# A recurrent scan with a routed and a shared network: the first norm's sums move to ScalarE, the group search is rewritten, and PE's order changes around one down projection

## The chip, the cores and the metric

The kernel runs on one core of a Trainium2 chip. The time is the device time of one launch in microseconds. Three runs of the kernel before gave 1134.12, 1133.47 and 1133.78 us, with a median of 1133.78 us.

## The reference

What is computed, for x of 8 x 256 x 512, a context of the same shape, and 64 experts:

```python
def wkv(decay, first, k, v):            # along the 256 tokens of each sequence, per channel
    w, u = -exp(decay), first
    aa, bb, pp = 0, 0, -1e38
    for t in range(256):
        q  = max(pp, u + k[t]); e1 = exp(pp - q); e2 = exp(u + k[t] - q)
        y[t] = (e1 * aa + e2 * v[t]) / (e1 * bb + e2)
        q2 = max(pp + w, k[t]); e1b = exp(pp + w - q2); e2b = exp(k[t] - q2)
        aa, bb, pp = e1b * aa + e2b * v[t], e1b * bb + e2b, q2
    return y

x = x + wkv(decay, first, layernorm(x), context)
h = layernorm(x)                        # 2048 tokens
scores = softmax(h @ gate.T)            # 64 experts in 8 groups of 8
keep   = the 3 groups with the largest maximum; w, i = top_k(scores inside them, 6)
# an expert takes at most 192 tokens; a choice beyond them goes to its slot 191
routed = sum over the 6 choices of w * (silu(g_e) * u_e) @ Wd[e].T,  g_e, u_e = tok @ Wg[e].T, tok @ Wu[e].T   # Wg, Wu: 352 x 512
shared = (silu(h @ Sg.T) * (h @ Su.T)) @ Sd.T        # Sg, Su: 704 x 512
x = x + routed + shared
```

Both `layernorm` have no scale or shift and eps 1e-5. Every product of matrices but the gate's is made of three products (high times high, high times low, low times high part).

## The kernel before, in words

The program has a front part, an expert part and an end. Each engine has its own list of instructions, written out by hand with semaphores; nothing is reordered, so the order of the calls in the code is the order on the engine.

**The front part** is one `step(i)` for each of the 8 sequences, on every engine (`front_steps`: steps written out at both ends, a loop between). A step holds three sequences at once: the scan of sequence i, the gate and the routing of i-1 and its shared network, and the last pieces of i-2. It also prepares the keys of i+1. The first norm of sequence i+1 runs so: VectorE (DVE) takes `bn_stats` of the two 128-token tiles and aggregates them (`aggregate`, `stat1`); GpSimd (POOL) makes from mean and variance the row values `rstd1` and `shift1` in four small instructions (`norm`, L462 to L467); ScalarE (ACT) normalises into the tile `kn` (`normalise`, L637); PE turns `kn` (`transpose_in`, L1371, 8 transposes); ACT copies the turned keys into `kb` (`evac_k`, L597). The tile `kn` serves a second time in each step, as `hx`, for the second norm.

For the group search, DVE takes the maximum of each group of 8 experts, compares all 8 maxima of a token with all 8 (`group_compare`, L947 and L948), breaks ties with a triangle of ones, adds, counts, and keeps groups that fewer than 3 others beat.

On PE a step is, in order: `up(j, 0)` and `up(j, 1)` of the shared network (24 products each, L1384), `down(j-1, 1)` (18 products, L1399), an overflow transpose and 12 slot products, the turn of `kn`, `up(j, 2)`, the turn of the scan's result `e1` (L1449), which DVE then subtracts from `xall` (L1126), `up` 3 to 5, the second norm's turn, the gate's products (L1461), and `down(j, 0)`. `j` is i-1. Before each `up(j, m)` PE waits for DVE's product m-2 (`hid_done`).

On ACT the step opens with two exponentials of the scan (L667, L670), the softmax's exponentials (L644), `token_numbers` (four instructions, L653 and L654), the exponential of the denominator (L679), one copy of a down projection (`take_y`, L622), then `normalise` for `kn`, a logarithm and an exponential (L689, L691), a table load (L693) and the shared network's Silu (L606).

**The expert part** (from about 376 us) takes 64 experts in 32 pairs. For each, weights are loaded by SP, split into high and low parts by ACT and DVE, token rows are gathered by POOL's indirect DMAs (L547), turned by PE (`bring_x`, L1510), multiplied (`gate_up_a` L1520, `gate_up_b` L1533, `down_rows` L1562), and added to `y_rows` in HBM by POOL's indirect DMAs (L561). Two front pieces are left when it begins: `down(7, 0)` and `down(7, 1)`.

**The end**: after the last additions SP reads back the 64 extra rows that hold each expert's last slot into `last_out` (L402), reads back all of `y_rows` (8 DMAs, L404), PE spreads the extra rows to the tokens that overflowed (16 products, L1601), DVE adds (L1360), and SP writes the output (8 DMAs, L408).

## Time and profile before

| quantity | value |
|---|---|
| median of three runs | 1133.78 us |
| the profiled execution's own time | 1132.72 us |
| its span | 1131.1 us |
| PE busy, share of the span | 1013.2 us, 90% |
| DVE busy | 901.7 us, 80% |
| ACT busy | 733.1 us, 65% |
| POOL busy | 550.6 us, 49% |
| mean DMA rate | 205 GB/s |

The profiled execution is 1.62 us longer than its span. The chain that ended last gives 68% of the span to PE, 13% to DVE, 7% to time in which an engine waited for nothing that the profile shows, 5% to POOL and 4% to ACT. A busy share of 90% for PE doesn't say that PE is the limit everywhere: the span has three parts with limits of their own, and the share has to be read in each of them. The row with the granted clock matters too: 1.00 is 2.4 GHz, 0.50 is 1.2 GHz.

### The profile page before, as it was taken

How to read it: one execution, taken by the hardware profiler on the slowest of the kernel's cores; microseconds unless marked ns; L12 is line 12 of the kernel's file. 1: busy time of each engine (PE TensorE's matmuls, PEld its weight loads, DVE VectorE, ACT ScalarE, POOL GpSimd, SP SyncE). 2: the span in 40 equal slices, each digit the busy share in tenths (PEclk: the TensorE clock that was granted, in tenths of full speed). 3: DMA queues.
4: the chain of work that ended last, by engine and by line, in shares of the span. 5: the costliest groups of instructions: out<-in, count | busy, mean ns of one | idle time of the engine just before them, and what ended most of it. 6: DMA issues, size and time to landing. Idle time of an engine off the chain costs nothing.

```text
span 1131.1 us, 19552 instructions
## 1 busy us (share of the span) xinstructions
PE 1013.2 (90%) x6055; PEld 921.3 (81%) x6055; DVE 901.7 (80%) x1428; ACT 733.1 (65%) x1147; POOL 550.6 (49%) x623
## 2 busy tenths in 40 slices
PE   0478889889988799999999999999999999999955
PEld 0367787778777699999999999999999999999942
DVE  6889999999965568887887888788788878878733
ACT  2636556564643468877777787777778778877720
POOL 5544454544223325455455546554754655556340
PEclk9988898899899899999999999999999999999997
DMA  8113323222233769999999999999999999998638
GB/s 299 58 39 84 87 67 84 76 78 56 66 101 134 255 209 263 278 267 275 272 271 278 265 277 270 272 273 270 275 268 270 273 275 270 276 276 265 135 60 314
DMA packets 85052, 231.42 MB, mean 205 GB/s; under 512 B 11424, under 2 KB 11552, under 8 KB 84896
## 3 DMA queue, kind: packets, MB, share of 16 engines
q1 hardware_dynamic: 58688, 168.85, 44.9%
q0 software_dynamic: 26336, 62.23, 25.5%
q8 instruction: 15, 0.25, 0.1%
q14 instruction: 13, 0.11, 0.0%
HBM read 188.22 MB, written 39.67 MB: 201 GB/s over the span
## 4 chain that ended last, share of the span: by engine, by line
PE 68%; DVE 13%; issue 7%; POOL 5%; ACT 4%; DMA 1%; DVEq 0%; POOLq 0%; SPq 0%; ACTq 0%
PE bank L1520 22%; PE bank L1533 15%; PE bank L1562 11%; PE bank L1564 8%; PE bank L1510 2%; PE bank L1384 2%; POOL rstd L465 2%; DVE pp L1058 2%; PE bank L1601 1%; PE bank L1399 1%; PE bank L1542 1%; PE bank L1511 1%; POOL nmean L462 1%; DVE e2b L1061 1%; DVE d L1063 1%
## 5 line engine op out<-in xcount | busy, mean ns | idle before, releaser
L561 POOL DMA_INDIRECT y_rows<-rows,si x128 | 224.0, 1750 | 288.6 <-issue 192.2
L1520 PE MATMUL bank<-whi_gu,xp 128*128 128x352 f32 x1024 | 263.0, 329 | 0.0
L1192 DVE TENSOR_TENSOR wlo_gu<-raw_gu,whi_gu 128x1408 fp32r<-128x1408 f32 x126 | 203.8, 1618 | 31.4 <-ACT whi_gu L737 31.4
L1520 PEld LDWEIGHTS bank<-whi_gu,xp 128*128 128x128 f32 x1024 | 182.0, 190 | 0.0
L737 ACT ACTIVATE whi_gu<-raw_gu 128x1408 fp32r<-128x1408 f32 x126 | 170.2, 1377 | 0.8
L1533 PE MATMUL bank<-whi_gu,xp 128*128 128x352 f32 x512 | 165.6, 326 | 3.0 <-DVE xp L1270 3.0
L1520 PE MATMUL bank<-wlo_gu,xp 128*128 128x352 f32 x512 | 165.8, 324 | 0.0
L1533 PE MATMUL bank<-wlo_gu,xp 128*128 128x352 f32 x512 | 165.3, 324 | 0.0
L1562 PE MATMUL bank<-whi_d,hp 128*128 128x512 f32 (+1 forms) x384 | 155.8, 406 | 2.1 <-DVE rows L1308 2.1
L547 POOL DMA_INDIRECT xg<-hx_rows,gi x96 | 103.7, 1080 | 49.8 <-POOL gi L543 28.1
L1384 PE MATMUL bank<-hT_hi,sgu_hi 128*128 128x256 f32 x352 | 105.3, 299 | 11.0 <-DVE th L882 10.4
L1292 DVE SCALAR_TENSOR_TENSOR xall<-xall,wcol,bank 128x352 f32<-128x352 f32 x64 | 37.1, 580 | 83.1 <-ACT xall L769 83.1
L1384 PE MATMUL bank<-hT_lo,sgu_hi 128*128 128x256 f32 x352 | 101.5, 288 | 0.0
L1384 PE MATMUL bank<-hT_hi,sgu_lo 128*128 128x256 f32 x352 | 101.4, 288 | 0.0
L1533 PEld LDWEIGHTS bank<-whi_gu,xp 128*128 128x128 f32 x512 | 96.9, 189 | 4.7 <-DVE xp L1270 3.2
L1533 PEld LDWEIGHTS bank<-wlo_gu,xp 128*128 128x128 f32 x512 | 97.0, 189 | 1.4
L1520 PEld LDWEIGHTS bank<-wlo_gu,xp 128*128 128x128 f32 x512 | 97.4, 190 | 0.0
L480 POOL TENSOR_TENSOR shid_lo<-th,shid_hi 128x256 fp32r<-128x256 f32 (+1 forms) x46 | 42.7, 930 | 100.3 <-ACT shid_hi L614 100.3
L769 ACT ACTIVATE xall<-bank 128x352 f32<-128x352 f32 x64 | 29.8, 465 | 86.8 <-PE bank L1520 86.8
L1562 PEld LDWEIGHTS bank<-whi_d,hp 128*128 128x128 f32 (+1 forms) x384 | 72.2, 188 | 16.3 <-issue 2.5
L1384 PEld LDWEIGHTS bank<-hT_hi,sgu_hi 128*128 128x128 f32 x352 | 69.6, 198 | 16.6 <-DVE th L882 13.1
L1262 DVE TENSOR_TENSOR wlo_d<-raw_d,whi_d 128x1024 fp32r<-128x1024 f32 x64 | 77.7, 1214 | 0.8 <-ACT whi_d L745 0.8
(220 smaller groups left out, 2506.0 us busy)
## 6 DMA issues: line engine op xcount, KB each, us to landing
raw_gu<-in_wgu SPq DMA_DIRECT2D x126, 704.0 KB, 5.6
raw_d<-in_wd SPq DMA_DIRECT2D x64, 512.0 KB, 4.3
raw_d<-in_wd SPq DMA_DIRECT2D x64, 192.0 KB, 5.4
xall<-in_x SPq DMA_DIRECT2D x8, 512.0 KB, 4.2
v<-in_ctxv SPq DMA_DIRECT2D x8, 512.0 KB, 3.7
xall<-in_ctxt POOLq DMA_DIRECT2D x8, 512.0 KB, 5.6
hx_rows<-kn SPq DMA_DIRECT2D x8, 512.0 KB, 2.8
y_rows<-xall SPq DMA_DIRECT2D x8, 512.0 KB, 3.7
```

Source lines behind the costliest of these rows:

```text
L480: nc.gpsimd.tensor_tensor(shid_lo[at, m, :], th[at, m, :], shid_hi[at, m, :].bitcast(F32), ALU.subtract).then_inc(S["split_done"], 1)
L547: pool.indirect_dma_start(out=xg[s][:, h, :], out_offset=None, in_=hx_dram[:, :], in_offset=bass.IndirectOffsetOnAxis(ap=gi[s][h][:, :], a ...
L561: pool.indirect_dma_start(out=y_dram[:, :], out_offset=bass.IndirectOffsetOnAxis(ap=si[s][h][:, :], axis=0), in_=from_rows, in_offset=None ...
L737: nc.scalar.activation(whi_gu[s][:, n * k:n * (k + 1), :], raw_of(e, s)[:, n * k:n * (k + 1), :], ACT.Copy).then_inc(S["whi_gu_done"], 1)
L1192: V.tensor_tensor(wlo_gu[s][:, n * k:n * (k + 1), :], raw_of(e, s)[:, n * k:n * (k + 1), :], whi_gu[s][:, n * k:n * (k + 1), :].bitcast(F3 ...
L1262: V.tensor_tensor(wlo_d[s][:, 0:2, :], raw_d[s][:, 0:2, :], whi_d[s][:, 0:2, :].bitcast(F32), ALU.subtract)
L1292: V.scalar_tensor_tensor(hid[s], sil[0], wcol[of][:, s:s + 1], GA[:, 1, 0:M], ALU.mult, ALU.mult).then_inc(S["hida_done"], 1)
L1384: r = mm(UP[m % 2][:, q * SEQ:(q + 1) * SEQ], a[:, k, c:c + P], z[:, k, :], start=(k == 0 and n == 0), stop=(k == DC - 1 and n == 2))
L1520: r = mm(GA[:, q, 0:M], part_a(xp[of], P, k, s, half), w[s][:, k, q * M:(q + 1) * M], start=(k == 0 and n == 0), stop=(k == DC - 1 and n = ...
L1533: r = mm(GB[:, h, 0:M], part_b(xp[of], P, k, s), w[s][:, k, h * M:(h + 1) * M], start=(k == 0 and n == 0), stop=(k == DC - 1 and n == 1))
L1562: mm(RA[:, :], part_a(hp, w, c, s, half), wt[s][0:w, c, :], start=(c == 0 and n == 0), stop=(c == len(MC) - 1 and n == 2))
L1564: r = mm(RB[:, :], part_b(hp, w, c, s), wt[s][0:w, c, :], start=(c == 0 and n == 0), stop=(c == len(MC) - 1 and n == 1))
```

## The change

Seven edits in one:

1. **First norm on ACT.** For sequences 1 to 7 the `bn_stats` and the aggregation leave DVE. ACT takes a copy of each tile with a sum (`first_sums`, after the scan's second exponential), POOL makes the negative mean (`nmean1`), ACT takes the squares about the mean with a sum (`first_squares`, after `token_numbers`), and POOL makes `ve`, `rstd1` and `shift1` (`norm_first`). Both ACT functions write their unused output into `kn`, so the wait for `h_out` moves ahead of them.
2. **Group search.** Two `max` (8 sorted values per token), a copy that replaces the last five by values never met, and two `match_replace` that wait for each other, in place of five instructions.
3. **Order on PE.** The turn of `kn` now stands ahead of `down(j-1, 1)`.
4. **Order on ACT.** `take_y(i-2, 1)` and the overflow copy move from ahead of `silu(i-1, 1)` to behind `split(i-1, 0)`.
5. **Start of the expert part.** `down(7, 1)` moves behind both halves of `bring_x(0, ...)`, and DVE's `take_y(7, 1)` behind `x_low`; the first `gate_up_a` waits for it (`y_last`).
6. **The last rows.** SP reads 62 of the 64 extra rows once expert 61 has been added, and takes the last two from the tile `rows` on the chip; only the read of `y_rows` waits for the last additions.
7. **A memset.** DVE clears `last_out` ahead of the last low part of the down weights instead of behind it.

The core of the diff:

```diff
@@ -396,10 +398,16 @@
             load_d_next(EXP - 1, 1)
-            sp.wait_ge(S["added"], 32 * EXP)
+            sp.wait_ge(S["added"], 32 * (EXP - 2))
             sp.wait_ge(S["last_zero"], 1)
             for t in range(NT):
-                sp.dma_start(last_out[t * EXP:(t + 1) * EXP, t, :], y_dram[LAST_ROW:DUMP_ROW, :]).then_inc(S["fin_last"], 16)
+                sp.dma_start(last_out[t * EXP:(t + 1) * EXP - 2, t, :], y_dram[LAST_ROW:DUMP_ROW - 2, :]).then_inc(S["fin_last"], 16)
+            for s in range(2):
+                sp.wait_ge(S["rows_done"], EXP - 1 + s)
+                for t in range(NT):
+                    n = (t + 1) * EXP - 2 + s
+                    sp.dma_start(last_out[n:n + 1, t, :], rows[1][(s + 1) * SB - 1:(s + 1) * SB, 2, :]).then_inc(S["fin_last"], 16)
+            sp.wait_ge(S["added"], 32 * EXP)
             for b in range(BATCH):
                 sp.dma_start(xall[:, NT * b:NT * (b + 1), :],
                              y_dram[b * SEQ:(b + 1) * SEQ, :].rearrange("(t p) d -> p t d", p=P)).then_inc(y_back[b], 16)
...
@@ -461,12 +466,25 @@
             norm(mv1, rstd1, shift1, "stat1", "rstd1_ready", 0, 0)
+
+            def norm_first(n, k):
+
+                pool.wait_ge(S["xsum_ready"], n)
+                hold(pool)
+                nc.gpsimd.tensor_scalar(nmean1[:, :], xsum[:, :], -1.0 / D, None, ALU.mult).then_inc(S["nmean1_ready"], 1)
+                pool.wait_ge(S["xsq_ready"], n)
+                hold(pool)
+                nc.gpsimd.tensor_scalar(ve[:, :], xsq[:, :], 1.0 / D, EPS, ALU.mult, ALU.add).then_inc(S["pool_step"], 1)
+                pool.wait_ge(S["pool_step"], 8 + 2 * k + 1)
+                nc.gpsimd.tensor_tensor(rstd1[:, :], ve[:, :], mhalf[:, :], ALU.pow).then_inc(S["pool_step"], 1)
+                pool.wait_ge(S["pool_step"], 8 + 2 * k + 2)
+                nc.gpsimd.tensor_tensor(shift1[:, :], nmean1[:, :], rstd1[:, :], ALU.mult).then_inc(S["rstd1_ready"], 1)
...
                 for t in range(NT):
                     c = nc.scalar.activation(to[:, t, :], xall[:, bass.ds(NT * n + t, 1), :].rearrange("p a d -> p (a d)"),
                                              ACT.Identity, bias=shift[:, t:t + 1], scale=rstd[:, t:t + 1])
                 c.then_inc(S[ready], 1)
+
+            def first_sums(n):
+
+                act.wait_ge(S["x_in"], 16 * (n + 1))
+                hold(act)
+                for t in range(NT):
+                    c = nc.scalar.activation(kn[:, t, :], xall[:, bass.ds(NT * n + t, 1), :].rearrange("p a d -> p (a d)"),
+                                             ACT.Copy, accum_out=xsum[:, t:t + 1])
+                c.then_inc(S["xsum_ready"], 1)
+
+            def first_squares(n):
+                act.wait_ge(S["nmean1_ready"], n)
+                hold(act)
+                for t in range(NT):
+                    c = nc.scalar.activation(kn[:, t, :], xall[:, bass.ds(NT * n + t, 1), :].rearrange("p a d -> p (a d)"),
+                                             ACT.Square, bias=nmean1[:, t:t + 1], accum_out=xsq[:, t:t + 1])
+                c.then_inc(S["xsq_ready"], 1)
             def softmax_exp(j):
@@ -668,11 +704,18 @@
                 c.then_inc(S["decay_ready"], 1)
                 act.wait_ge(S["d2_ready"], i + 1)
                 nc.scalar.activation(e2b[:, :, 1:PAD], e2b[:, :, 1:PAD], ACT.Exp).then_inc(S["inject_ready"], 1)
+                if not last:
+                    if any_yet(16 * i):
+                        act.wait_ge(S["h_out"], 16 * i)
+                    act.wait_ge(S["k_tr"], i + 1)
+                    first_sums(i + 1)
                 if some:
                     softmax_exp(i - 1)
                 if has_two_before(i):
                     token_numbers(i - 2)
+                if not last:
+                    first_squares(i + 1)
...
@@ -680,8 +723,6 @@
                 if has_two_before(i):
                     take_y(i - 2, 0)
                 if not last:
-                    if any_yet(16 * i):
-                        act.wait_ge(S["h_out"], 16 * i)
                     normalise(i + 1, kn, rstd1, shift1, "rstd1_ready", "kn_ready")
@@ -694,9 +735,6 @@
                     silu(i - 1, 0)
                 if not last:
                     evac_k(i + 1)
-                if has_two_before(i):
-                    take_y(i - 2, 1)
@@ -704,6 +742,9 @@
                     for m in range(1, 5):
                         silu(i - 1, m)
                         split(i - 1, m - 1)
+                        if m == 1 and has_two_before(i):
+                            take_y(i - 2, 1)
+                            overflow(i - 2)
                 if any_yet(16 * i):
                     act.wait_ge(S["h_out"], 16 * i)
...
@@ -939,29 +980,31 @@
             def group_maxima(j):
                 dve.wait_ge(S["route_step"], ROUTE_STEPS * j + 2)
-                V.tensor_reduce(gm[:, :, :], groups(ex), AX.X, ALU.max).then_inc(S["route_step"], 1)
-
-            def group_compare(j):
+                V.tensor_reduce(gm[:, :, 0:GROUPS], groups(ex), AX.X, ALU.max).then_inc(S["route_step"], 1)
+
+            def group_order(j):
                 dve.wait_ge(S["route_step"], ROUTE_STEPS * j + 3)
-                V.tensor_tensor(ggt[:], each(gm[:, :, :], GROUPS), own(gm, GROUPS), ALU.is_gt)
-                V.tensor_tensor(geq[:], each(gm[:, :, :], GROUPS), own(gm, GROUPS), ALU.is_equal).then_inc(S["route_step"], 1)
-
-            def group_ties(j):
+                hold(dve)
+                for t in range(NT):
+                    r = V.max(g8[:, t, :], gm[:, t, 0:GROUPS])
+                r.then_inc(S["route_step"], 1)
+
+            def group_bounds(j):
                 dve.wait_ge(S["route_step"], ROUTE_STEPS * j + 4)
-                V.tensor_tensor(geq[:], geq[:], tri[:, :, :].unsqueeze(1).to_broadcast([P, NT, GROUPS, GROUPS]), ALU.mult).then_inc(S["route_step"], 1)
-
-            def group_beaten(j):
-                dve.wait_ge(S["route_step"], ROUTE_STEPS * j + 5)
-                V.tensor_tensor(ggt[:], ggt[:], geq[:], ALU.add).then_inc(S["route_step"], 1)
-
-            def group_count(j):
-                dve.wait_ge(S["route_step"], ROUTE_STEPS * j + 6)
-                V.tensor_reduce(gcnt[:, :, :], ggt[:], AX.X, ALU.add).then_inc(S["route_step"], 1)
+                V.tensor_copy(g8[:, :, TOPG:GROUPS], gm[:, :, GROUPS:2 * GROUPS - TOPG]).then_inc(S["route_step"], 1)
+
+            def group_taken(j):
+
+                for t in range(NT):
+                    dve.wait_ge(S["route_step"], ROUTE_STEPS * j + 5 + t)
+                    hold(dve)
+                    V.match_replace(out=gleft[:, t, :], in_to_replace=g8[:, t, :], in_values=gm[:, t, :],
+                                    imm_value=-8.0).then_inc(S["route_step"], 1)
             def group_keep(j):
                 dve.wait_ge(S["route_step"], ROUTE_STEPS * j + 7)
-                V.tensor_scalar(gcnt[:, :, :], gcnt[:, :, :], float(TOPG), None, ALU.is_lt).then_inc(S["route_step"], 1)
+                V.tensor_scalar(gcnt[:, :, :], gleft[:, :, 0:GROUPS], -7.0, None, ALU.is_lt).then_inc(S["route_step"], 1)
             def kept_scores(j):
                 dve.wait_ge(S["route_step"], ROUTE_STEPS * j + 8)
...
@@ -1071,14 +1114,7 @@
                     h_low(i - 1)
                 if isinstance(i, int) and i == 1:
                     shared_down_low()
-                if not last:
-                    dve.wait_ge(S["x_in"], 16 * (i + 2))
-                    hold(dve)
-                    bn_stats(i + 1, 0)
-                    bn_stats(i + 1, 1).then_inc(S["stats_step"], 1)
                 route(row_maximum)
-                if not last:
-                    aggregate(mv1, "stat1", 2 * i + 2)
...
             take_y(BATCH - 1, 0)
-            take_y(BATCH - 1, 1)
             x_low(0, 0, 0)
             x_low(0, 0, 1)
+            take_y(BATCH - 1, 1)
             dve.wait_ge(S["y_half"], 16 * 4)
@@ -1347,8 +1383,8 @@
             hidden_a(EXP - 1, PAIRS - 1, 1, 1)
             hidden_low_first(PAIRS - 1)
             hidden_low_rest(PAIRS - 1)
+            V.memset(last_out, 0.0).then_inc(S["last_zero"], 1)
             wlod(EXP - 1, 1)
-            V.memset(last_out, 0.0).then_inc(S["last_zero"], 1)
             sum_rows(EXP - 2, 0, 1)
             sum_rows(EXP - 1, 1, 1)
@@ -1433,13 +1469,13 @@
                 if some:
                     up(j, 0)
                     up(j, 1)
+                if not last:
+                    pe.wait_ge(S["kn_ready"], i + 2)
+                    transpose_in(kn, "k_tr")
                 if has_two_before(i):
                     down(j - 1, 1)
                     overflow(j - 1)
                     slots(j - 1)
-                if not last:
-                    pe.wait_ge(S["kn_ready"], i + 2)
-                    transpose_in(kn, "k_tr")
                 if some:
                     up(j, 2)
@@ -1491,7 +1527,6 @@
             for m in range(4, 6):
                 up(j, m)
             down(j, 0)
-            down(j, 1)
@@ -1514,6 +1549,8 @@
             def gate_up_a(e, s, of):
                 if any_yet(e):
                     pe.wait_ge(S["hida_done"], e)
+                else:
+                    pe.wait_ge(S["y_last"], 2 * NT)
                 for q in range(2):
                     for k in range(DC):
@@ -1567,6 +1604,7 @@
             pe.wait_ge(S["tables_ready"], 1)
             bring_x(0, 0, 0)
             bring_x(0, 0, 1)
+            down(BATCH - 1, 1)
             def pair(q, s):
                 some, last = not (isinstance(q, int) and q == 0), is_last_pair(q)
@@ -1594,7 +1632,7 @@
             down_rows(EXP - 1, PAIRS - 1, 1)
-            pe.wait_ge(S["fin_last"], 16 * NT)
+            pe.wait_ge(S["fin_last"], 16 * 3 * NT)
```

PE, in the loop's step, before: the end of `down(j-1, 1)` (L1399), the overflow transpose, the slot products, the turn of the keys, `up(j, 2)`.

```order
L1399 MATMUL bank<-sd_lo,shid_hi 128x512
L1399 MATMUL bank<-sd_hi,shid_lo 128x512
L1418 MATMUL bank<-ident,ovf 128x128 [waits ovf_ready]
L1422 REGISTER_ALU
L1426 MATMUL bank<-slot1h,val1h 128x192 [waits val_done,onehot_ready]
L1426 MATMUL bank<-slot1h,val1h 128x192 x11
L1441 REGISTER_ALU
L1371 MATMUL bank<-ident,kn 128x128 [waits kn_ready]
L1371 MATMUL bank<-ident,kn 128x128 x7
L1379 REGISTER_ALU
L1384 MATMUL bank<-hT_hi,sgu_hi 128x256 [waits hid_done]
```

PE at the same place now: the end of `up(j, 1)` (L1420), the turn of the keys (L1407), and the start of `down(j-1, 1)` (L1435).

```order
L1420 MATMUL bank<-hT_lo,sgu_hi 128x256
L1420 MATMUL bank<-hT_hi,sgu_lo 128x256
L1473 REGISTER_ALU
L1407 MATMUL bank<-ident,kn 128x128 [waits kn_ready]
L1407 MATMUL bank<-ident,kn 128x128 x7
L1432 ISA
L1435 MATMUL bank<-sd_hi,shid_hi 128x512 [waits y_copied]
L1435 MATMUL bank<-sd_lo,shid_hi 128x512
L1435 MATMUL bank<-sd_hi,shid_lo 128x512
```

The turn of the keys, with its wait for `kn_ready`, now stands ahead of 18 products, one transpose and 12 slot products, which stood ahead of it.

ACT, in the loop's step, before: the scan's second exponential (L670), then the softmax's (L644).

```order
L670 ACTIVATE e2b<-e2b 128x4x256 [waits d2_ready]
L644 ACTIVATE ex,ssum<-bank,nmx 128x64 [waits mx_ready]
L644 ACTIVATE ex,ssum<-bank,nmx 128x64
L649 ISA
L653 ACTIVATE val1h<-eq,pid 128x6x64 [waits tab_done,route_step]
```

ACT at the same place now:

```order
L706 ACTIVATE e2b<-e2b 128x4x256 [waits d2_ready]
L709 REGISTER_ALU
L662 ISA [waits k_tr,h_out]
L665 ISA [waits x_in]
L665 ACTIVATE kn,xsum<-xall 128x512
L665 ISA
L665 ACTIVATE kn,xsum<-xall 128x512
L680 ACTIVATE ex,ssum<-bank,nmx 128x64 [waits mx_ready]
L680 ACTIVATE ex,ssum<-bank,nmx 128x64
```

Two instructions over a tile each, with the waits for `k_tr`, `h_out` and `x_in`, now stand between them. The squares stand further down, between the token numbers (L690) and the denominator's exponential (L722):

```order
L690 ACTIVATE val1h<-eq,tileno 128x6x64
L673 ACTIVATE kn,xsq<-xall,nmean 128x512 [waits nmean1_ready]
L673 ACTIVATE kn,xsq<-xall,nmean 128x512
L722 ACTIVATE e<-d 128x1024 [waits y_tr,d3_ready]
L639 REGISTER_ALU [waits zero_out,down_done]
L640 ACTIVATE zrow<-bank 128x512 [waits y_evac]
L656 ACTIVATE kn<-xall,shift,rstd 128x512 [waits rstd1_ready]
L656 ACTIVATE kn<-xall,shift,rstd 128x512
```

The wait for `h_out` that stood directly ahead of `kn` has moved to the first of these places, and everything that follows on ACT stands behind `nmean1_ready` now.

SP, at the end of the program, before:

```order
L386 DMA raw_d<-in_wd 128x2x512 [waits wlo_d_done]
L387 DMA raw_d<-in_wd 96x512
L402 DMA raw_d<-y_rows 64x512 [waits last_zero,added]
L402 DMA raw_d<-y_rows 64x512
L404 DMA xall<-y_rows 128x2x512 x8
L408 DMA out<-xall 128x2x512 [waits fin_add] x8
```

SP at the same place now:

```order
L388 DMA raw_d<-in_wd 128x2x512 [waits wlo_d_done]
L389 DMA raw_d<-in_wd 96x512
L404 DMA raw_d<-y_rows 62x512 [waits last_zero,added]
L404 DMA raw_d<-y_rows 62x512
L409 DMA raw_d<-rows 1x16x32 [waits rows_done]
L409 DMA raw_d<-rows 1x16x32
L409 DMA raw_d<-rows 1x16x32 [waits rows_done]
L409 DMA raw_d<-rows 1x16x32
L412 DMA xall<-y_rows 128x2x512 [waits added]
L412 DMA xall<-y_rows 128x2x512 x7
```

The reads into `last_out` (raw_d) no longer stand behind the wait for the last addition, which is now that of the reads into `xall`.

## Rows read from the trace of the kernel before

**Rows 1.** Windows: start:end, length, busy us (x) per engine, clock, DMA share, GB/s
```profile
400.00:1080.00 680.00, 680.00 (x4036) 636.62 (x4036) 553.12 (x707) 524.51 (x766) 369.13 (x418) 1.00 0.91 263
```

**Rows 2.** DVE timeline, one step: start, us, engine, line, operation, [idle before <-releaser]
```profile
197.33 1.29 DVE L1126 TENSOR_TENSOR xall<-xall,bank 128x512 f32 x2 [0.78 <-PE bank L1449]
...
217.20 1.27 DVE L868 BATCH_NORM_STATS2 st<-xall 128x6 f32 x2
...
218.62 0.25 DVE L874 BATCH_NORM_AGGREGATE mv<-st 128x2 f32<-128x6 f32 x2
...
222.21 2.30 DVE L1091 TENSOR_TENSOR_SCAN aa<-e1b,e2bv 128x1028 f32<-128x1028 f32 x1
...
224.60 1.22 DVE L1098 TENSOR_TENSOR e<-e,bb 128x1024 f32<-128x1024 f32 x1
...
228.54 0.29 DVE L947 TENSOR_TENSOR ggt<-gm 128x128 f32<-128x128 f32 x1
...
231.31 0.42 DVE L882 TENSOR_TENSOR th<-th,bank 128x256 f32<-128x256 f32 x1 [0.76 <-ACT th L606]
...
237.20 1.29 DVE L1126 TENSOR_TENSOR xall<-xall,bank 128x512 f32 x2 [0.78 <-PE bank L1449]
```

**Rows 3.** POOL timeline, same step: the first norm's row steps
```profile
218.96 2.08 POOL L462 TENSOR_TENSOR nmean<-mv,mone 128x2 f32<-128x2 f32 x1 [5.44 <-DVE mv L874]
...
222.31 2.71 POOL L465 TENSOR_TENSOR rstd<-ve,mhalf 128x2 f32<-128x2 f32 x1
225.09 0.79 POOL L467 TENSOR_TENSOR shift<-nmean,rstd 128x2 f32<-128x2 f32 x1
```

**Rows 4.** ACT timeline, same step, and the second step's keys
```profile
218.70 0.31 ACT L644 ACTIVATE ex<-bank,nmx 128x64 f32<-128x64 f32 x1 [3.22 <-DVE nmx L930]
...
221.32 1.05 ACT L679 ACTIVATE e<-d 128x1024 f32<-128x1024 f32 x1
...
226.02 1.52 ACT L637 ACTIVATE kn<-xall,shift,rstd 128x512 f32 x2 [3.16 <-POOL shift L467]
...
66.67 1.52 ACT L637 ACTIVATE kn<-xall,shift,rstd 128x512 f32<-128x512 f32 x2 [5.62 <-POOL shift L467]
```

**Rows 5.** PE timeline, same step
```profile
224.96 0.40 PE L1399 MATMUL bank<-sd_hi,shid_hi 128*128 128x512 f32 x1
...
230.53 1.04 PE L1371 MATMUL bank<-ident,kn 128*128 128x128 f32 x8
231.78 0.39 PE L1384 MATMUL bank<-hT_hi,sgu_hi 128*128 128x256 f32 x1 [0.21 <-DVE th L882]
...
234.64 0.28 PE L1384 MATMUL bank<-hT_hi,sgu_lo 128*128 128x256 f32 x1
235.88 1.09 PE L1449 MATMUL bank<-ident,e 128*128 128x128 f32 x8 [0.96 <-DVE e L1118]
```

**Rows 6.** PE timeline at 360 us, and the window from there
```profile
360.54 0.79 PE L1399 MATMUL bank<-sd_hi,shid_hi 128*128 128x512 f32 x1 [2.25 <-DVE shid_lo L888]
...
360.54:363.90 3.36, 3.36 (x8) 2.68 (x9) 1.47 (x1) 0.00 (x0) 2.32 (x3) 0.50 0.99 411
```

**Rows 7.** Start of the expert part: PE row, window, one gather
```profile
376.51 0.43 PE L1533 MATMUL bank<-whi_gu,xp 128*128 128x352 f32 x1 [2.98 <-DVE xp L1270]
...
376.51:380.80 4.29, 4.29 (x17) 4.29 (x18) 1.63 (x1) 0.33 (x2) 0.00 (x0) 0.62 1.02 331
...
L547 POOL DMA_INDIRECT xg<-hx_rows,gi x1: 1012/1012/1012, 366.1 to 366.1; - x1
...
DMA to landing us min/median/max: 4.0/4.0/4.0
```

**Rows 8.** SP timeline and a window, end of the program
```profile
1105.56 1.15 SPq L402 DMA_DIRECT2D raw_d<-y_rows  x2
1106.76 4.63 SPq L404 DMA_DIRECT2D xall<-y_rows  x8
...
1109.00:1129.00 20.00, 16.80 (x32) 7.08 (x32) 10.99 (x16) 0.00 (x0) 0.00 (x0) 0.84 1.05 395
```

39 lines of the change are left out of this document (19 added, 20 removed).

## The prediction

> **What bounds the kernel now.** I read the windows first, then each engine's timeline of one loop step of the front part, then the start of the expert part and the end. In the windows PE is busy for all 680 us of the expert part at a granted clock of 1.00 [rows 1]: nothing in the change removes a product there, so these 680 us stay. What can move is the front part (to about 360 us), the passage to the expert part, and the end.
>
> In the front part one step lasts from one subtraction of the turned scan result to the next: 237.20 - 197.33 = 39.87 us [rows 2]. DVE is nearly full in it. It waits twice: 0.76 us for the Silu and 0.78 us for PE's turn of the scan result. The Silu is late through a chain: DVE's statistics, POOL's four row instructions (218.96 to 225.88), ACT's keys (226.02 to 227.54), then ACT's logarithm, exponential, table load and Silu [rows 3, 4]. POOL's instructions are tiny, but last as long as what DVE does: `nmean` ends at 221.04; `rstd` starts 0.10 us behind the start of DVE's second scan (222.21), which ends at 224.51, and ends 0.51 us after it; `shift` starts at 225.09 inside the sum of 224.60 to 225.82 and ends at 225.88 [rows 2, 3]. So a POOL instruction that starts inside such a DVE instruction stands until it ends.
>
> PE in this step runs the down half from 224.96, the slot products, and the key turn at 230.53; then `up 2` from 231.78, and it waits 0.96 us for the scan result [rows 5]. It has about 1 us to spare, no more.
>
> **The norm on ACT.** DVE loses the two `bn_stats` (1.27, net 1.20 as the next one starts before the end) and the aggregation (0.25, net 0.16 by the same overlap): 1.36 us in each of seven steps [rows 2]. ACT gains the sums: bound above by the two key tiles, 1.52 us [rows 4], plus a read of each sum (0.1, estimated), 1.7; they fit in the 3.22 us in which ACT waits for the row maxima [rows 4]. The squares, another 1.2 to 1.7 us, stand behind the token numbers. In before's times: softmax at 217.50 (218.70 less 1.20), squares at 218.70 + 2.62 - 1.20 = 220.12, their end near 221.7. The scan that ended at 224.51 now ends at 223.15. So POOL's `ve` waits until 223.15. What follows decides the whole step. `rstd` can start some 0.07 us later (as `shift` did behind `rstd`: 225.02, 225.09), near 223.22; DVE's next long sum started 0.09 us behind the scan's end (224.60 against 224.51), thus near 223.24. If `rstd` is first, it ends by 223.85, `shift` stands to the sum's end (223.24 + 1.22 = 224.46), and the keys are ready at 224.5 + 0.14 + 1.52 = 226.2, 1.35 us earlier than 227.54. If the sum is first, `rstd` ends at 224.97, `shift` at 225.7, and the keys are ready at 227.3, only 0.2 earlier. I take the first, since whoever's row starts earlier went first in [rows 2, 3]; but the margin is hundredths of a microsecond.
>
> On this place the Trainium skill speaks against the change. SBUF — State Buffer, "SBUF: two separate sides": GpSimd and a DVE instruction with two SBUF inputs share one port pair as an exclusive lock, held for the whole instruction by whichever starts first. By [rows 2, 3] the trace agrees (2.71 us for two numbers per row). By the rule, moving the sums off DVE doesn't free POOL's three later instructions from DVE's long ones, and the result is that of the rival below.
>
> **The group search.** Five DVE instructions of about 0.3 us (0.29, [rows 2]; 1.5 us to the keep) become six short ones: I put 1.0 us, bounds 0.6 and 1.6. It ends ahead of a 0.76 us wait for the Silu [rows 2], so it is worth nothing in a step; the gain only lengthens that wait.
>
> **The key turn ahead of the down half.** PE reaches the place at 224.96 and now waits for the keys. From their readiness to the subtraction stand: 0.05, the turn 0.85, down half, overflow and slots 230.53 - 224.96 = 5.57, `up 2` 234.64 - 231.78 + 0.12 = 2.98, the turn of the scan result to the subtraction 237.20 - 235.88 = 1.32 [rows 2, 5]: 10.8 us. Before, only 5.2 of these stood behind the keys. With the keys at 226.2 the subtraction comes at 237.0 against 237.20: -0.2 us a step. The break-even is keys at 226.4. DVE and the Silu chain are earlier by over 1 us and wait for PE. So the 1.36 + 0.5 us taken from DVE bring 0.2: PE is the limit that replaces it. Five steps (2 to 6) hold a down half ahead: 5 x 0.2 = -1.0. Behind PE's waiting turn stand the down half, so `take_y` and POOL's `add_y` of it; ACT has them later in its order too, and both have 3 us until the second norm.
>
> Step 1 has no down half: its keys (68.19, [rows 4]) gate the Silu directly, 1.3 us earlier: -1.3 (bounds -1.35, -0.2). Step 0: POOL's clamp and `nmean1` now meet both scans, and ACT's exponential stands behind the squares; between -1.1 and +1.4, I take 0. Step 7 has no first norm: 0.
>
> **The passage.** Before, down half, turns of x, ACT and DVE parts, then PE waits 2.98 us until 376.51, and its first 16 products take 4.2 us as the clock falls to a mean of 0.62 [rows 7]. Now the third gather lands at 366.1 + 4.0 = 370.1 [rows 7], the turns take 1.4 (12 at the pace of the key turn's 8 in 1.04), the down half 4.5 behind them (5.57 less about 1.1 for overflow and slots, [rows 5]), while ACT and DVE prepare x: PE is ready at 376.0, nearly as before, but without a wait, so that the 16 products take 2.6: -2.0. PE idles 3.4 us ahead of the gathers though; after 2.25 us at 360.54 the clock was at 0.50 for 3.36 us [rows 6]; then the down half is 1.7 slower: -0.3. I take -1.5, bounds -2.3 and +1.1. `load_d`, the last store of y and the gather behind it move by 4 us; the down weights are first split by ACT behind the first Silu and two other splits, and the gather is turned a pair later, so I count nothing; if one is late, up to +2.
>
> **The end.** The two reads of `last_out` leave the path: the reads of `y_rows` start at 1105.56 instead of 1106.76, -1.2 [rows 8]. From 1109 the DMA engines are full (share 1.05, 395 GB/s, [rows 8]); the 0.26 MB less ahead of them (2 x 64 rows of 2 KB) are another 0.65. PE's 16 products run ahead in eight banks. I take -1.8, bounds -1.0 and -2.5. The moved memset fills a wait: 0.
>
> **Sum:** 0 - 1.3 - 1.0 - 1.5 - 1.8 = -5.6 us on the profiled 1132.72 us (span 1131.1 and 1.62 around it), 1127.1; that execution lies 1.06 us below the median of 1133.78, so the median should be 1128.2.
>
> **Rivals.**
> *PE waits at the turn, and the clock falls.* POOL's `rstd` loses to the sum; keys at 227.3; the subtraction at 238.1, +0.9 a step. PE then idles 2.3 us, as ahead of 360.54, where the clock was at 0.50 for 3.36 us [rows 6], which costs 1.7. If that comes in half of the five steps: 5 x (0.9 + 0.85) = +8.8. With -0.2 for step 1 and -3.3 elsewhere: +5.3, 1139.1; in all steps: 1143. It decides from keys at 226.4 on. For it: POOL stalls in every step. Against: PE's shorter waits of 0.96 us leave the clock at 1.00.
> *The same without a fall of the clock:* 5 x 0.9 - 0.2 - 3.3 = +1.0, 1134.8, no measurable change.
> *POOL gets through between DVE's instructions,* keys near 224.9 as PE arrives: the subtraction at 235.7, 5 x -1.5 = -7.5; with -1.35 and -3.3 it is -12.2, 1121.6. Against it: ACT's squares end inside the scan.
> *The change doesn't do what it says:* sums on ACT longer than the gap would delay the softmax; 3.22 us against 1.7 says no, and I give it no share.
>
> **How the numbers follow.** Forecast (1128.2) 0.43, clock rival 0.27, no change 0.14, early POOL 0.16. Faster by over 0.2% (2.3 us, what a measurement tells from no change): 0.43 + 0.16 = 0.59; same 0.14; slower 0.27. The forecast's own range is 1125.5 to 1131; to hold 8 in 10 it goes down to 1121 and up to 1139.5.
>
> **What would show it.** In a loop step: POOL's `rstd1` under 1 us rather than over 1.5; keys ready 1.2 us behind the end of `up 1`; no long DVE wait but one for the turned scan result of over 1 us; a step of 39.6 us. Falls of the clock ahead of the down half would show the first rival. At the passage: no PE wait between the down half and the first expert product, clock 1.00 there. At the end: reads of `y_rows` directly behind the last addition, and the output's last store earlier by 1.8. It is wrong if the steps are longer than 39.9, or if the passage shows a new wait for a gather or for down weights.

## The result, and the profile after

The changed kernel takes 1135.73 us (median of 22 runs), the kernel before 1133.51 us in the same comparison: ratio 1.002, 95% interval 1.0013 to 1.0026. So it is about 2.2 us slower, where 5.6 us less was forecast. The profiled executions stand at 1136.07 and 1132.72 us, 3.35 apart, so the traces hold about 1 us more of difference than the medians.

I compare them at places that both programs pass, first DVE's subtraction of the turned scan result, once a step. In the kernel before it stood at 39.13, 78.63, 118.23, 157.61, 197.33, 237.20, 276.59 and 313.87 us; in the changed kernel it stands at 41.52, 80.60, 120.06, 159.61, 199.20, 238.76, 278.34 and 316.07.

| stretch | after - before, us | forecast |
|---|---|---|
| to step 0's subtraction | +2.39 | 0 |
| step 1 | -0.42 | -1.3 |
| steps 2 to 6 | -0.22 | -1.0 |
| step 7 | +0.45 | 0 |
| on to the last token block's first down half (360.54, now 364.17) | +1.43 | 0 |
| on to the turns of the second gathered rows (392.04, now 396.22) | +0.55 | } -1.5 |
| on to the last turns of hidden rows (1082.96, now 1085.96) | -1.18 | } |
| to the end of the span | +0.30 | -1.8 |

Step 0, and the last three lines of step 1, in the timeline of the kernel after (start us, duration us, engine, line, operation, in brackets the idle time before and its releaser):

```profile
21.67 3.00 POOL L517 TENSOR_SCALAR d<-d 128x1024 f32<-128x1024 f32 x1 [9.47 <-DVE d L1106]
...
23.75 1.99 DVE L1124 TENSOR_TENSOR e2bv<-e2b,v 128x1024 f32<-128x1024 f32 x1
...
24.73 1.29 POOL L510 DMA_DIRECT2D xall<-in_ctxt  x1
...
25.77 2.30 DVE L1127 TENSOR_TENSOR_SCAN aa<-e1b,e2bv 128x1028 f32<-128x1028 f32 x1
...
26.10 2.00 POOL L480 TENSOR_SCALAR nmean<-xsum 128x2 f32<-128x2 f32 x1
...
28.21 0.72 ACT L673 ACTIVATE kn<-xall,nmean 128x512 f32<-128x512 f32 x1 [5.56 <-POOL nmean L480]
...
29.64 1.04 ACT L722 ACTIVATE e<-d 128x1024 f32<-128x1024 f32 x1
...
30.71 1.23 DVE L1134 TENSOR_TENSOR e<-e,bb 128x1024 f32<-128x1024 f32 x1 [2.64 <-ACT e L722]
...
61.32 2.28 DVE L1122 TENSOR_TENSOR_SCAN bb<-e1b,e2b 128x1028 f32<-128x1028 f32 x1
...
62.12 2.69 POOL L480 TENSOR_SCALAR nmean<-xsum 128x2 f32<-128x2 f32 x1 [4.47 <-ACT kn L665]
...
63.52 1.19 DVE L1124 TENSOR_TENSOR e2bv<-e2b,v 128x1024 f32<-128x1024 f32 x1
```

POOL's clamp starts inside the first scan and lasts 3.00 us; behind it stand the issue of a transfer and then `nmean1`, which starts inside the second scan and ends with it, at 28.1. ACT waits 5.56 us for that number with the squares, and the exponential for the denominator, ready to run since 24.7, stands behind the squares until 29.64. DVE waits 2.64 us for it. Step 1 has a smaller form of the same: `nmean1` stands 2.69 us, through the rest of the first scan (to 63.60) and through the product behind it (to 64.71).

One loop step after, the one that answers to [rows 2 to 5], 1.87 us later at its start:

```profile
199.20 1.29 DVE L1161 TENSOR_TENSOR xall<-xall,bank 128x512 f32 x2 [2.01 <-PE bank L1485]
...
225.08 0.72 POOL L485 TENSOR_TENSOR rstd<-ve,mhalf 128x2 f32<-128x2 f32 x1
...
225.11 1.24 DVE L1134 TENSOR_TENSOR e<-e,bb 128x1024 f32<-128x1024 f32 x1
...
225.87 0.53 POOL L487 TENSOR_TENSOR shift<-nmean,rstd 128x2 f32<-128x2 f32 x1
...
226.52 1.52 ACT L656 ACTIVATE kn<-xall,shift,rstd 128x512 f32 x2 [1.57 <-POOL shift L487]
...
228.09 1.09 PE L1407 MATMUL bank<-ident,kn 128*128 128x128 f32 x8 [1.16 <-ACT kn L656]
...
231.81 0.42 DVE L923 TENSOR_TENSOR th<-th,bank 128x256 f32<-128x256 f32 x1 [0.78 <-ACT th L624]
...
237.49 1.04 PE L1485 MATMUL bank<-ident,e 128*128 128x128 f32 x8
...
238.76 1.28 DVE L1161 TENSOR_TENSOR xall<-xall,bank 128x512 f32 x2 [2.00 <-PE bank L1485]
```

`rstd` starts 0.03 us ahead of DVE's sum and takes 0.72 us; `shift` starts inside the sum and ends with it. The keys are ready at 228.04, 28.84 us behind the step's start. PE waits 1.16 us for them and then not again up to the subtraction; DVE waits 2.00 us for PE. From the keys on, PE is the limit of the step.

The passage and the tail, in PE's timeline after, and the granted clock in windows (start:end, length, busy us of each engine, clock, DMA share, GB/s):

```profile
364.17 0.50 PE L1435 MATMUL bank<-sd_hi,shid_hi 128*128 128x512 f32 x1 [2.25 <-DVE shid_lo L929]
...
373.94 0.66 PE L1545 MATMUL bank<-ident,xg 128*128 128x128 f32 x2 [3.59 <-DMA xg<-hx_rows,gi]
...
376.39 0.78 PE L1435 MATMUL bank<-sd_hi,shid_hi 128*128 128x512 f32 x1
...
382.27 0.43 PE L1570 MATMUL bank<-whi_gu,xp 128*128 128x352 f32 x1
...
396.22 0.58 PE L1545 MATMUL bank<-ident,xg 128*128 128x128 f32 x2 [3.86 <-DVE xp L1306]
...
1085.96 0.44 PE L1579 MATMUL bank<-ident,xall 128*128 128x128 f32 x2 [1.17 <-DVE xall L1328]
...
1096.45 0.76 PE L1599 MATMUL bank<-whi_d,hp 128*128 128x512 f32 x1 [2.10 <-DVE rows L1344]
```

```profile
328.00:336.00 8.00, 7.77 (x27) 6.28 (x26) 6.95 (x26) 2.79 (x6) 1.40 (x2) 0.57 0.60 211
...
372.00:380.00 8.00, 6.06 (x22) 5.38 (x23) 2.05 (x4) 3.84 (x7) 3.06 (x3) 0.57 0.51 149
...
395.00:403.00 8.00, 6.78 (x35) 6.78 (x36) 4.38 (x8) 2.63 (x8) 3.98 (x5) 0.79 0.92 315
...
1088.00:1092.00 4.00, 3.21 (x10) 2.56 (x11) 2.69 (x6) 1.96 (x3) 0.25 (x2) 0.66 0.44 65
```

And the end, in the timeline of SP's queue after:

```profile
1091.64 0.60 SPq L404 DMA_DIRECT2D raw_d<-y_rows  x2
1096.33 8.36 SPq L409 DMA_DIRECT2D raw_d<-rows  x4
1110.37 4.11 SPq L412 DMA_DIRECT2D xall<-y_rows  x8
1115.34 10.20 SPq L416 DMA_DIRECT2D out<-xall  x8
```

PE waits 3.59 us for the gathers. Then the turns and the first part of the down half run at the low clock: 2.45 and 5.95 us, where 1.4 and 4.5 were assumed. The windows from 328 and from 1088 hold falls where the trace of before has a clock of 1.00. Before, the rows that answer to the two of the tail, and the window that answers to the one from 395, were these:

```profile
391.00:399.00 8.00, 6.96 (x28) 6.96 (x29) 4.23 (x7) 2.12 (x6) 0.00 (x0) 0.57 0.75 269
...
1082.96 0.44 PE L1542 MATMUL bank<-ident,xall 128*128 128x128 f32 x2 [1.17 <-DVE xall L1292]
...
1091.94 0.47 PE L1562 MATMUL bank<-whi_d,hp 128*128 128x512 f32 x1 [2.13 <-DVE rows L1308]
```

From 391 the clock stood low for longer before (a mean of 0.57) than it does at that place now (0.79). That is where the -1.18 of the table arises: the next turn of gathered rows stood at 412.76 and stands at 415.74, 2.98 us later, and 2.99 to 3.00 is the distance from there to the tail's turns. So the expert part itself didn't change, and in the trace the whole passage is 0.65 us shorter (3.63 to 2.98): 0.55 lost up to the turns of the second gathered rows, and 1.20 gained behind them, where the fall is shorter.

From the tail's turns to the last rows' products it is 8.98 us against 10.49 now, with the same products between; from there to the last addition's issue 9.24 against 9.83. The reads of the sums do follow the last addition sooner: it was issued at 1101.18 before and 1106.28 after, so 5.58 us became 4.09; from there to the span's end 24.34 became 24.03. The edit gives 1.8 us, and the slower stretches of the tail take 2.1 (1.51 and 0.59), which leaves the +0.30 of the table.

### The profile page after: what moved, and what is told of

Read it like the earlier page. It is cut to its first block, busy times and chain, and to the rows that moved or that the text cites. A ratio compares the mean times of both kernels' runs of the same rounds, so it can differ in the third digit from the quotient of the medians.

```text
span 1134.4 us, 19639 instructions
## 1 busy us (share of the span) xinstructions
PE 1016.6 (90%) x6055; PEld 924.1 (81%) x6055; DVE 889.9 (78%) x1421; ACT 751.2 (66%) x1203; POOL 533.2 (47%) x621
## 4 chain that ended last, share of the span: by engine, by line
PE 71%; DVE 12%; issue 5%; ACT 5%; POOL 3%; DMA 2%; DVEq 0%; SPq 0%; POOLq 0%; ACTq 0%
PE bank L1557 22%; PE bank L1570 14%; PE bank L1599 12%; PE bank L1601 8%; PE bank L1435 4%; PE bank L1420 3%; PE bank L1545 3%; DVE pp L1101 1%; PE bank L1546 1%; PE bank L1579 1%; DVE e2b L1104 1%; DVE slot1h L1095 1%; DVE d L1106 1%; ACT kn L656 1%; PE bank L1407 1%
## 5 line engine op out<-in xcount | busy, mean ns | idle before, releaser
L565 POOL DMA_INDIRECT xg<-hx_rows,gi x96 | 102.1, 1064 | 49.8 <-POOL gi L561 28.1
L1420 PE MATMUL bank<-hT_hi,sgu_hi 128*128 128x256 f32 x352 | 104.9, 298 | 8.9 <-DVE th L923 8.9
L1420 PE MATMUL bank<-hT_lo,sgu_hi 128*128 128x256 f32 x352 | 101.2, 287 | 0.0
L1420 PE MATMUL bank<-hT_hi,sgu_lo 128*128 128x256 f32 x352 | 101.0, 287 | 0.0
L1420 PEld LDWEIGHTS bank<-hT_hi,sgu_hi 128*128 128x128 f32 x352 | 69.2, 196 | 13.3 <-DVE th L923 10.7
```

The lines of the kernel that those rows point to most:

```text
L565: pool.indirect_dma_start(out=xg[s][:, h, :], out_offset=None, in_=hx_dram[:, :], in_offset=bass.IndirectOffsetOnAxis(ap=gi[s][h][:, :], a ...
L1420: r = mm(UP[m % 2][:, q * SEQ:(q + 1) * SEQ], a[:, k, c:c + P], z[:, k, :], start=(k == 0 and n == 0), stop=(k == DC - 1 and n == 2))
```

## The experiments

All times are medians; each ratio is to the kernel before, run in the same comparison (1133.2 to 1133.6 us).

### Step 0's norm back on DVE

```
-                if not last:           (ACT: sums; the same for the squares)
+                if some and not last:
                     ...
                     first_sums(i + 1)
...
+                if not some:            (DVE, ahead of the first scan; then the aggregation)
                     ...
+                    bn_stats(1, 0)
+                    bn_stats(1, 1).then_inc(S["stats_step"], 1)
...
```

> The changed kernel with the next step's first norm taken by DVE and POOL in step 0 alone, as in the kernel before (statistics ahead of the first scan, then the aggregation); the other six first norms stay on ACT. Theory A (step 0 holds 2.4 us: ACT's squares wait for POOL's nmean1, which stands behind POOL's clamp and DVE's two scans, and the exponential for the denominator stands behind the squares): the first subtraction goes from 41.5 back to 39.1 us and the whole from 1135.7 to 1133.3, about the kernel before. Rival B (the delay of step 0 is only an offset that a later wait, such as the first weights' or the gathers', takes up): the first subtraction is early again but the time stays at 1135.7.

Measured 1133.9 us, ratio 1.000 (0.9991 to 1.0009), 1.8 less than the changed kernel. In the timeline of this kernel the exponential is early again, and the subtraction stands at 39.35:

```profile
22.69 1.06 ACT L724 ACTIVATE e<-d 128x1024 f32<-128x1024 f32 x1 [1.30 <-POOL d L517]
...
39.35 1.28 DVE L1170 TENSOR_TENSOR xall<-xall,bank 128x512 f32<-128x512 f32 x2 [2.13 <-PE bank L1494]
```

Theory A holds, with 1.8 us for the 2.4 it named: step 0's loss reaches the end.

### PE's key turn behind the down half again

```
-                if not last:
-                    pe.wait_ge(S["kn_ready"], i + 2)
-                    transpose_in(kn, "k_tr")
                 if has_two_before(i):
                     down(j - 1, 1)
                     overflow(j - 1)
                     slots(j - 1)
+                if not last:
+                    pe.wait_ge(S["kn_ready"], i + 2)
+                    transpose_in(kn, "k_tr")
...
```

ACT's copies of that half move back with it; the two orders were not tried apart.

> The changed kernel with PE's turn of the next keys behind the down projection's second half again (and ACT's copies of that half where they were). All else of the change stays. Theory A (PE is the limit of a step and waits 1.16 us for the keys ahead of the down half; with the turn behind it the keys are long there, and PE loses that wait): steps 2 to 6 go from 39.5 to 38.4 us, the whole from 1135.7 to about 1130.2. Theory B (the turn ahead is what the earlier keys need to be worth anything; behind the down half the step is bound by something else, as before the change): steps of 39.5 to 39.9, 1135.7 to 1137.5.

Measured 1128.78 us, ratio 0.9964 (0.9954 to 0.9974): 7 us less than with the turn ahead. This is the largest single piece of the change, and it is a loss. In its timeline:

```profile
194.86 1.28 DVE L1161 TENSOR_TENSOR xall<-xall,bank 128x512 f32 x2 [1.01 <-PE bank L1485]
...
227.44 1.04 PE L1407 MATMUL bank<-ident,kn 128*128 128x128 f32 x8
...
227.48 0.42 DVE L923 TENSOR_TENSOR th<-th,bank 128x256 f32<-128x256 f32 x1 [0.79 <-ACT th L624]
...
231.56 1.10 PE L1485 MATMUL bank<-ident,e 128*128 128x128 f32 x8 [0.21 <-DVE e L1153]
...
232.89 1.28 DVE L1161 TENSOR_TENSOR xall<-xall,bank 128x512 f32 x2 [0.79 <-PE bank L1485]
```

This step takes 38.03 us, and PE meets the keys without a wait. Steps 2 to 6 take 191.03 us in all (79.89 to 270.92), a mean of 38.21 against 39.59 before. So Theory A is right, and too small by 0.2 us a step. DVE is nearly full again, as before the change, and the 1.38 us are what the forecast took off it with the two `bn_stats` and the aggregation (1.36).

### The same turn, put ahead in the kernel before

The reverse of that diff, ACT's copies included, and nothing else; the norm stays on DVE.

> The kernel before with one edit: PE's key turn ahead of the down half (and ACT's copies of that half behind the second Silu). First norm on DVE, old search, old passage and end. Theory A (keys ready at 227.5 in the step that starts at 197.3, and 10.8 us of PE behind them: the subtraction at 238.4 instead of 237.2, in five steps +5.7 us): 1138.9. Rival B (PE's longer wait also lowers its clock in steps where it now doesn't): 1142 or more. Rival C (the order doesn't matter, PE has room): 1133.2.

Measured 1140.08 us, ratio 1.0061 (1.0048 to 1.0073), +6.6 us: between A and B, nearer to A. The subtraction that opens a step there, PE's rows, and the next subtraction:

```profile
200.60 1.28 DVE L1126 TENSOR_TENSOR xall<-xall,bank 128x512 f32 x2 [1.99 <-PE bank L1449]
...
230.87 1.09 PE L1371 MATMUL bank<-ident,kn 128*128 128x128 f32 x8 [3.10 <-ACT kn L637]
...
240.28 1.04 PE L1449 MATMUL bank<-ident,e 128*128 128x128 f32 x8
...
241.54 0.69 DVE L1126 TENSOR_TENSOR xall<-xall,bank 128x512 f32 x1 [1.99 <-PE bank L1449]
```

The keys are ready 30.2 us behind the step's start, as in [rows 4] (227.54 - 197.33), and 10.7 us of PE follow: 40.94. The chain of the forecast (keys plus 10.8) holds to 0.1 us, and five steps of 40.9 instead of 39.6 are the whole 6.6. The clock falls once a step here too, as in every kernel, and no more often.

### The old group search, with the turn behind

> The changed kernel with PE's key turn behind the down half and the old group search by comparisons. Theory A (even at 38.0 us a step DVE waits 0.79 us for the Silu right behind the group search, so that the 0.5 us are hidden as forecast): 1128.8, as with the short search. Rival B (DVE is the limit there; 0.3 to 0.5 us in each of six steps come back): 1130.6 to 1131.8.

Measured 1128.62 us, ratio 0.9967 (0.9955 to 0.9979), the same as with the short search. Theory A holds: the search is hidden. The trace of the changed kernel has it at 1.34 us (229.19 to 230.53), not 1.0, as instructions that wait for each other stand 0.15 us apart, twice inside it.

### The passage back, and the passage alone

```
             down(j, 0)
+            down(j, 1)
             ...
             bring_x(0, 0, 1)
-            down(BATCH - 1, 1)
```

DVE's copy of that half and the wait for it ahead of the first `gate_up_a` go back too.

> The changed kernel with the last down half ahead of the turns of the first gathered rows again, as in the kernel before. Theory A (the edit gives 1.5 us as forecast, by filling PE's wait for the prepared rows): 1137.2. Theory B (the trace's net 0.65 us: PE now waits 3.6 us for the gathers, its clock falls, and the down half runs at half speed, which gives back most): 1136.4. Rival C (that fall costs more than the wait it fills): 1135.0 or less.

Measured 1134.51 us, ratio 1.0014 (1.0005 to 1.0023). Theories A and B lie above the interval; it is Rival C by its median, but the interval overlaps the changed kernel's (1.0013 to 1.0026). Then the edit in the kernel before:

> The kernel before with the passage edit alone: the last down half behind the turns of the first gathered rows. Theory A (the edit is worth nothing or costs: PE waits 3.5 us for the gathers instead of 3.0 us for the prepared rows, turns and down half run at the low clock, and the first down projection of the tail, far behind, takes 10.5 instead of 9.0 us as in each run with the edit so far): 1133.4 to 1134.5. Forecast's view (-1.5): 1131.9.

Measured 1133.87 us, ratio 1.0004 (0.9996 to 1.0013). So the edit is worth nothing that can be measured by itself, and surely not 1.5 us. Its PE waits 3.56 us for the gathers, and the clock is low behind that wait:

```profile
370.00:374.00 4.00, 4.00 (x18) 3.58 (x17) 1.54 (x3) 2.98 (x7) 1.34 (x2) 0.57 0.66 204
```

### The down half cut in two around the turns

Against the unsplit form of the changed kernel the edit reads:

```
+            pe.wait_ge(S["y_last"], 2 * NT - 1)
+            down_part(1, 0, 3)
             bring_x(0, 0, 0)
             bring_x(0, 0, 1)
-            down(BATCH - 1, 1)
+            down_part(1, 3, len(SC)).then_inc(S["down_done"], 1)
```

> The kernel before with the passage edit in another form: 9 of the last down half's 18 products ahead of the turns of the first gathered rows, 9 behind; first norm, key turn, search and end as before. Theory A (the wait of 3.6 us is what spoiled the edit: filled, it costs no fall of the clock, and the passage is 2 to 3 us shorter): 1130.5 to 1131.5, and the trace shows a wait below 1 us ahead of the turns and the clock at 1.00 in turns and rest of the down half. Rival B (the clock falls there anyway; only the filled wait itself counts): 1132.5 to 1133.5. The forecast's term for the unsplit edit was -1.5.

Measured 1130.41 us, ratio 0.9972 (0.9962 to 0.9982): -3.2 us. PE's timeline and two windows of that kernel:

```profile
368.69 0.47 PE L1391 MATMUL bank<-sd_hi,shid_hi 128*128 128x512 f32 x1 [0.87 <-DVE xall L911]
...
371.07 0.44 PE L1512 MATMUL bank<-ident,xg 128*128 128x128 f32 x2
...
375.59 0.43 PE L1537 MATMUL bank<-whi_gu,xp 128*128 128x352 f32 x1 [0.70 <-DVE xp L1270]
```
```profile
368.00:376.00 8.00, 6.52 (x32) 4.82 (x33) 3.05 (x6) 3.84 (x7) 3.70 (x7) 1.00 0.67 214
...
376.00:384.00 8.00, 8.00 (x51) 7.76 (x50) 4.75 (x5) 3.75 (x5) 0.00 (x0) 1.00 0.92 305
```

No wait in these rows is over 0.87 us, and the clock stays at 1.00 from 368 to 384. Theory A holds, 0.1 us below its range. In the changed kernel:

> The changed kernel with that same split of the last down half and nothing else. Theory A (3 us, as much as the split brought in the kernel with both repairs of the front part): 1132.5 to 1133. Rival B (there it was bound to where the falls of the clock lay in that kernel; here less): 1134 to 1135.7.

Measured 1131.37 us, ratio 0.9986 (0.9977 to 0.9995): 4.4 us less than the changed kernel (3.9 by the ratios), more than either theory said. The two kernels agree: what was bad was the wait that the whole half, moved behind the gathers, had opened. How much of the gain is the filled wait and how much the clock, these runs don't separate.

### The end back, and the end alone

> The changed kernel with the end of the kernel before: the last rows are read in two transfers after all additions, memset behind the weight split. Theory A (the edit is worth 1.8 us as forecast and the trace hides it, since the clock fell twice in the tail of that execution, by chance): 1137.5, with the reads of the sums starting 1.2 us later behind the last addition. Rival B (the edit gives nothing, as the end is bound by transfers of the whole output): 1135.7. Rival C (the edit itself brings the clock falls of the tail, by the moved memset): 1135 or less.

Measured 1137.45 us, ratio 1.0034 (1.0021 to 1.0048), 1.7 us more than the changed kernel: Theory A.

> The kernel before with the edit at the end alone. Theory A (worth 1.8 us by itself, as forecast and as undoing it in the changed kernel cost 1.7): 1131.6. Rival B (alone it is worth less, as the tail's clock in the kernel before falls in the wait for the additions, and would now fall in PE's products): 1132.5 to 1133.4.

Measured 1132.23 us, ratio 0.9984 (0.9976 to 0.9993), -1.2, and by the ratio -1.8. Both agree with the forecast of 1.8 within their intervals; the median lies between Theory A and Rival B and doesn't decide between them. This kernel is the same program as the one before up to 360 us, and yet the clock fell in its last step, where the trace of before has 1.00 (next to it the window of the kernel before):

```profile
328.00:336.00 8.00, 7.46 (x21) 5.53 (x22) 6.99 (x27) 3.00 (x8) 0.49 (x1) 0.62 0.36 139
```
```profile
328.00:336.00 8.00, 7.17 (x39) 5.79 (x40) 6.99 (x28) 3.01 (x9) 0.20 (x1) 1.00 0.32 127
```

From the last subtraction to the down half it takes 48.6 us against 46.67. The four traces with the front part of the kernel before have 46.7, 46.7, 47.9 and 48.6 us there; the four with the front part of the changed kernel have 46.7, 48.1, 48.2 and 48.4. So that fall comes with either front part and is missing with either, and the +1.43 of the table isn't shown to be the change's.

### What is left when the losses go

> The changed kernel with both: step 0's first norm on DVE and POOL, and PE's key turn behind the down half. Theory A (the two losses lie in different places and add): 1128.8 less 1.8 to 2.4 us, 1126.4 to 1127.0. Rival B (step 0's 2.4 us were an offset that only counted with the longer steps): 1128.8.

Measured 1125.77 us, ratio 0.9935 (0.9922 to 0.9948), 3.0 us less than with the turn behind alone, 0.6 below A's range: the two losses add.

> The same with the last down half ahead of the turns of the first gathered rows too, so that norm on ACT from step 1 on, the group search and the end are what is left of the change. Theory A (the passage edit costs about 1 us: PE's clock falls twice around the gathers' wait, and what it fills is a wait in which the clock recovers): 1 us less than the kernel with the passage edit, about 1125.7. Theory B (the edit is worth its trace's net, a gain of 0.6 us or nothing): 1127 to 1127.5. Forecast's own view (a gain of 1.5 us): 1128.

Measured 1125.46 us, ratio 0.9925 (0.9912 to 0.9937), 0.3 us less, within the intervals. That is A's number but not its difference of 1 us: the unsplit passage costs nothing that I can measure here either.

> The kernel before with one thing of the change, the first norm's sums on ACT, and that from step 1 on (step 0 on DVE). Key turn behind the down half, old group search, passage and end. Theory A (the norm on ACT carries all the gain of the best kernel so far but the end's 1.8 us: 1.4 us in each of steps 2 to 6): 1127.0 to 1127.5. Rival B (part of the gain was the group search or needs it): 1128.5 or more.

Measured 1125.32 us, ratio 0.9926 (0.9913 to 0.9939): -8.1 us, 2 us better than A, and the same as the kernel above, which has the new end and the short search too. So the norm on ACT carries all of that kernel's gain. Why the end brings nothing on this base isn't settled; the tail's clock differs between executions by as much as the edit is worth.

> The changed kernel with step 0's norm on DVE, key turn behind the down half, and the last down half cut in two at the passage: 9 of its 18 products ahead of the turns of the gathered rows (2.25 us of the 3.4 us in which PE waits there), 9 behind. Theory A (filling the wait shortens the passage by about 1 us and spares a fall of the clock): 1124.5 to 1125. Rival B (the position of falls, not the wait, decides, and a fall spared there comes later): 1125.8 as with the whole half behind.

Measured 1122.39 us (4 runs), ratio 0.9896 (0.9881 to 0.991), 11 us less than the kernel before and 13 less than the changed one, and 3.4 less than with the unsplit passage, where A had 1. It is the best kernel found: step 0 on DVE, the turn behind, the down half split, the new end and the short search.

## Why the prediction was wrong, step by step

Two terms of the sum went the wrong way, and they are the steps that failed: step 0 (0, measured +2.4 in the trace and +1.8 in the medians) and the passage (-1.5, measured +0.4 alone, within its interval nothing). Two more were too large: step 1 (-1.3, measured -0.42) and steps 2 to 6 (-1.0, measured -0.22).

**The loop steps were read rightly, and compared with the wrong step.** The keys were put at 226.2 in before's times and stood at 228.04 - 1.87 = 226.2; `rstd` was put first by 0.02 us and was first by 0.03, a margin on which the forecast might as well have missed; PE was the limit, and a step of 39.6 us was forecast and 39.46 to 39.59 measured. By the Trainium skill's rule on the port that POOL and DVE share (SBUF — State Buffer, "SBUF: two separate sides") the one that starts first holds it for its whole instruction. The trace agrees for `shift`, which started inside DVE's sum and ended with it, as the forecast's sum had it. `rstd` started first and didn't stand; but DVE's sum, which by the rule would have waited for it, took its usual time (1.24 us). The forecast had drawn from the rule that the result would be its rival's, and it wasn't. But the gain was taken against 39.87 [rows 2], the longest of five steps of 39.38 to 39.87 whose mean is 39.59. Against the mean the term of -1.0 is -0.2.

**The edit that mattered most was never priced apart.** The forecast saw that with the turn ahead only 0.2 of DVE's 1.9 us arrive, and took PE's order as given. The norm without the turn (and with step 0 on DVE) brings 8 us, and the turn takes 7 of them (6.6 in the kernel before). [rows 5] had it: with the down half first, PE works 5.57 us while the keys are made; with the turn first, these 5.57 us stand behind the keys.

**Step 0 failed as a term:** it was put at 0 and at most +1.4. The text named both causes, POOL's clamp and `nmean1` in the scans and ACT's exponential behind the squares, and gave them a middle value instead of adding them up: clamp 3.00, transfer 1.29, `nmean1` 2.00, squares 1.43, one behind the other.

**Step 1 failed in size,** as `nmean1` stood for 2.69 us in a scan and the product behind it; in loop steps it runs ahead of the scan and takes 0.23.

**The passage failed:** the wait of 3.4 us was foreseen (3.59), and the slower down half too, but the term took only 0.3 us off for it and gave 2.0 for a PE that is ready at 376.0. The turns ran slowly as well (2.45 us, not 1.4), the down half took 5.95 instead of 4.5, and PE was ready near 378.6 in before's times. With the wait filled the place is worth -3.2.

**The end** was right at -1.8 in its transfers and in the two runs that tried it in these kernels (1.7, and 1.2 or 1.8), though not on the base without the losses. **The clock rival** didn't come in the loop: a wait of 1.16 us, or of 3.10, brought no second fall in a step.

The parts measured alone or in the trace add up to 2.4 - 0.4 - 0.2 + 0.4 + 0.4 (step 7, where DVE sits idle 0.53 us instead of 0.15 in the group search) - 1.8 = +0.8. With step 0's norm back on DVE that idle time is 0.15 again and step 7 takes 37.35 us (37.73 in the changed kernel), with the same search; why, no run shows. So that experiment's 1.8 us stand for 2.4 + 0.4 of the sum, which by it is -0.2. The medians say +2.2, so 1.4 to 2.4 us stay open. The mean granted clock is 0.963 over the changed kernel's 22 runs and over 25 runs of the kernel before, so it doesn't show more time at the low clock. Replacing the unsplit passage by the split one took 4.4 off the changed kernel and 3.5 off the kernel before (1133.87 to 1130.41), so part of it may lie there.

## What to carry to other kernels

Price each part of a combined change against its own absence, not only the sum: a reordering that was meant to make use of an earlier result can stand in front of the very work that hid it. When a step's period is the base of a gain, take the mean of all its periods. Where a text names several waits on one chain, add them up. And before work is moved behind a transfer, look at the wait that it leaves open; fill that wait with a part of the work rather than with none or all.
